# Transposes two steps behind the scores instead of three, value products three instead of four

### What is the reference?

```python
q = (x @ Wq).reshape(b, s, H, K)
k = (x @ Wk).reshape(b, s, H, K)
v = (x @ Wv).reshape(b, s, H, D)
scores = jnp.einsum('bqhk,bshk->hbqs', q, k) / np.sqrt(K)
scores = jnp.where(scores == 0, -1e9, scores)
att = jax.nn.softmax(scores, axis=-1)
o = jnp.einsum('hbqs,bshd->bqhd', att, v).reshape(b, s, H * D)
o = o @ Wo + bo
y = o + x
...            # layer norm of y, added to h; layer norm of h; router and experts
```

### What does the change do?

`LAG` goes from 3 to 2. With it the transposes of step g are issued behind the scores of step g + 2 instead of g + 3, and the value products of step g behind the transposes of step g + 1 in PE's step g + 3 instead of g + 4. ScalarE's copies of the transposes into `pT` move in the same way, and there is one step less at the end. The projections, the router's work and everything on VectorE and GpSimd keep the steps that they have.

```diff
@@ -1377,7 +1377,7 @@
                 down(i, s)
 
 
-LAG = 3
+LAG = 2
```

### Where does the old version spend its time?

How to read it: one execution, slowest core, us unless ns; L and a number is a source line. 1 busy time by engine, 2 the same in 40 slices (tenths; PEclk the granted TensorE clock), 3 DMA queues, 4 the chain that set the end, 5 groups by cost and what they waited for, 6 DMA issues and landing times.

```text
span 608.6 us, 13438 instructions
## 1 busy us (share of the span) xinstructions
PE 543.3 (89%) x4058; PEld 503.4 (83%) x4059; DVE 443.4 (73%) x1337; ACT 379.5 (62%) x892; POOL 282.9 (46%) x497
## 2 busy tenths in 40 slices
PE   4796479999999999999999999999999998168994
PEld 4795348899899998998999989999999998168873
DVE  0415776778788888788888888879998885546662
ACT  3103357777777877777777777777776774235551
POOL 3013213444556545555555555565666654424333
PEclk9557598999999999999999999999999999579998
DMA  9900139971101101101110110111921100031000
GB/s 251 197 0 0 34 94 237 248 172 36 35 16 31 41 19 23 39 19 23 41 36 6 41 36 9 36 41 31 315 48 39 36 6 6 12 94 49 18 23 10
DMA packets 41629, 37.20 MB, mean 61 GB/s; under 512 B 3733, under 2 KB 33151, under 8 KB 41436
## 3 DMA queue, kind: packets, MB, share of 16 engines
q1 hardware_dynamic: 30748, 21.59, 14.1%
q0 software_dynamic: 8128, 13.51, 9.9%
q10 hardware_dynamic: 2688, 1.32, 1.0%
HBM read 12.90 MB, written 13.60 MB: 44 GB/s over the span
## 4 chain that ended last, share of the span: by engine, by line
PE 62%; issue 14%; DVE 11%; ACT 4%; DMA 3%; POOL 3%; DVEq 1%; ACTq 1%; POOLq 0%
PE O L1270 22%; PE PT L1257 11%; PE SL L1239 11%; PE Q L1223 5%; PE SL L1351 3%; DMA h_row<-in_txt_dram 3%; PE Q L1209 2%; PE Q L1201 2%; PE O L1361 2%; ACT QS L433 1%; ACT pT L487 1%; DVE ones_r L779 1%; DVE score L929 1%; DVEq L1051 1%; POOL out_dram L713 1%
## 5 line engine op out<-in xcount | busy, mean ns | idle before, releaser
L682 POOL TENSOR_SCALAR pn<-prob,rden 128x577 f32<-128x577 f32 x160 | 120.3, 752 | 193.4 <-DVE rden L913 190.7
L481 ACT ACTIVATE prob<-score,rmax 128x577 f32<-128x577 f32 x160 | 124.6, 779 | 73.1 <-DVE rmax L929 72.4
L920 DVE TENSOR_SCALAR zero_mark<-SL 128x577 f32<-128x577 f32 x160 | 121.3, 758 | 47.7 <-PE SL L1239 45.0
L929 DVE CUSTOM_DVE_ANT_0 score<-SL,zero_mark 128x577 f32<-128x577 f32 x160 | 121.1, 757 | 14.6 <-DVE zero_mark L920 9.4
L487 ACT ACTIVATE pT<-PT 128x640 f32<-128x640 f32 x160 | 112.3, 702 | 20.5 <-PE PT L1257 16.7
L1257 PE MATMUL PT<-ident,pn 128*128 128x128 f32 (+1 forms) x800 | 116.3, 276 | 4.5 <-ACT pT L487 4.5
L1270 PEld LDWEIGHTS O<-stage,pT 128*128 128x128 f32 (+1 forms) x800 | 97.5, 192 | 9.6 <-issue 9.6
L1270 PE MATMUL O<-stage,pT 128*128 128x128 f32 (+1 forms) x800 | 102.6, 275 | 0.0
L1270 PE MATMUL O<-V,pT 128*128 128x128 f32 (+1 forms) x800 | 102.2, 275 | 0.0
L1270 PEld LDWEIGHTS O<-V,pT 128*128 128x128 f32 (+1 forms) x800 | 96.3, 192 | 4.8 <-issue 4.8
L1257 PEld LDWEIGHTS PT<-ident,pn 128*128 128x128 f32 (+1 forms) x800 | 93.6, 142 | 7.2 <-ACT pT L487 6.9
(11 more groups left out here) (177 smaller groups left out, 897.9 us busy)
## 6 DMA issues: line engine op xcount, KB each, us to landing
QX<-QS POOLq DMA_DIRECT2D x80, 128.0 KB, 2.3
rows_by_expert<-blank SPq DMA_DIRECT2D x8, 660.0 KB, 5.4
rows_by_expert<-blank SPq DMA_DIRECT2D x8, 594.0 KB, 5.4
stage<-in_x_dram SPq DMA_DIRECT2D x12, 196.0 KB
stage<-in_L_ffn_W_dram SPq DMA_DIRECT2D x1, 2048.0 KB, 10.1
stage<-in_L_tok_W_dram SPq DMA_DIRECT2D x1, 1176.0 KB, 6.0
V<-rows_by_expert SPq DMA_DIRECT2D x17, 66.0 KB, 2.2
h_row<-in_txt_dram ACTq DMA_DIRECT2D x4, 256.0 KB, 13.8
```

The lines of the kernel that those rows point to most:

```text
L481: nc.scalar.activation(prob[:, g % 2, :], score[:, g % 2, :], ACT.Exp, bias=rmax[:, g % 2:g % 2 + 1], scale=-1.0, accum_out=den[:, g % 2:g ...
L682: nc.gpsimd.tensor_scalar(pn[:, m % 2, 0:S], prob[:, m % 2, :], rden[:, m % 2:m % 2 + 1], 1.0, ALU.mult, ALU.mult).then_inc(p_normed, 1)
L920: nc.vector.tensor_scalar(zero_mark[:, :], slots[g % 2][:, AT:AT + S], 0.0, -1e9 * K ** 0.5, ALU.is_equal, ALU.mult).then_inc(z_done, 1)
L929: nc.vector.tensor_tensor_reduce(score[:, g % 2, :], slots[g % 2][:, AT:AT + S], zero_mark[:, :], -(K ** -0.5), 3e38, ALU.add, ALU.min, rm ...
```

### What were the times without the change?

| | |
|---|---|
| time, median of 3 runs | 611.2 us |
| lowest and highest of the 3 | 609.85 and 913.17 us |
| profiled execution, its own time | 610.25 us |
| span of its trace | 608.6 us |
| PE busy | 543.3 us (89%) |
| DVE busy | 443.4 us (73%) |
| ACT busy | 379.5 us (62%) |
| POOL busy | 282.9 us (46%) |
| mean granted PE clock | 0.931 of full speed |
| chain that ended last | PE 62%, issue 14%, DVE 11% |

### What happened to the run time?

New time over old: 1.101, so slower.

The changed kernel took 670.98 us (median of 4 runs, 670.25 to 673.53), the kernel before 610.53 us (4 runs, 608.84 to 913.17). The ratio is 1.101, with a 95% interval of 1.096 to 1.105. One run of the kernel before, at 913.17 us, lies far outside the others; the median counts it, the ratio leaves it out.

What follows compares the result with a forecast made beforehand. The prediction took TensorE to set the attention's pace. To 611.2 us it added 38 us of residual waits and 2 us for the softmax, about 651 us, with 650 likeliest and a range of 641 to 660 us.

Steps and rivals of the forecast that it cites:

- which wait would come, and how long: Attention: TensorE's value products in step h = 3 wait 2.0 us for VectorE's residual, in 19 rows, 38 us.
- TensorE sets the pace and can't catch up: Attention: TensorE, busy 99.08 of 100 us, sets the pace; time it is made to wait is lost.
- the wait costs its own length and nothing else: Attention: the sum counted each residual wait at 2.0 us, 38 us in all, with no term for the clock.
- the price of two steps for the softmax: Attention transposes: probabilities ready only 0.3 us ahead, at times missed in VectorE's fullest steps; 2 us in all.
- the second term: Attention transposes: waits for probabilities with two steps for the softmax, estimated at 2 us in all.
- Its reason: Why 650 us was likeliest rather than about 651: the wait should absorb a little of other idle time.
- The way in which it might have ended not slower: TensorE's records overstate its busy time, so it runs ahead again after waits; near 612 us; within 2% had chance 0.03.

### Why was the prediction right on the waits and wrong on the size?

**The main cause, outright.** Moving the value products one step forward put a row's first ones ahead of VectorE's residual, which stayed in its step h = 4 and has to empty the same PSUM bank first. TensorE, which was busy 97.9% of the attention, stood still 37.1 us in 19 waits, and the clock that it lost behind 11 of them cost some 16.5 us more. With the residual alone moved one step forward as well, the changed kernel went from 670.98 to 622.76 us; with the residual left where it was and the waits filled with transposes that nobody reads, it took 654.06 us.

The time comes apart along the three kernels:

| step | time | difference |
|---|---|---|
| changed kernel | 670.98 us | |
| the same, waits filled, clock at 1.00 | 654.06 us | 16.9 us: nearly all the half clock |
| no filler, residual one step earlier | 622.76 us | 31.3 us: the waits for it |
| kernel before | 610.27 us | 12.5 us: lag of two, and the 5.7 us left of those waits |

**Right: which wait would come, and how long.** The prediction read it off the rows of before: the residual ends 2.0 us after the place that the value products would take, in each of 19 rows, 38 us. Measured: 1.95 us each in the mean, 37.1 us. It was right too that TensorE sets the pace and can't catch up. A late residual put alone into the kernel before, with its lag of three, gave 27.6 us of waits and 29.6 us of time.

**Wrong: that the wait costs its own length and nothing else.** This is the step that failed. The sum took it for given that TensorE's granted clock would stay at 1.00. In the changed kernel it fell to half behind 11 of the 19 waits, 0.96 in the mean over the attention. Against the kernel with the residual moved, which has the same lag at clock 1.00, the same matmuls of the attention were busy 450.16 instead of 433.17 us, 17.0 us more. With the waits filled instead, the rows in which the clock had fallen got shorter by some 16.5 us. The term was missing from the sum, and it is some 17 of the 21 us between the 650 us that were forecast and 670.98 us.

**Too small: the price of two steps for the softmax.** The prediction gave it 2 us. The waits for the probabilities were 8.7 us, in few places: 0.7 us once at the start, about 0.5 us in step h = 0 of nine rows of the first three images, 0.5 to 0.9 us in step h = 7 in the last image. In the first three images VectorE puts the choice of the expert and the layer norm's addition to h ahead of the reciprocal there. In the changed kernel:

```profile
303.93 0.76 DVE L920 TENSOR_SCALAR zero_mark<-SL 128x577 f32<-128x577 f32 x1
304.60 0.28 DVE L857 TENSOR_SCALAR hot<-order,best,valid 128x8 fp32r<-128x8 f32 x1
304.79 0.34 DVE L824 SCALAR_TENSOR_TENSOR h_row<-scaled,stat,h_row 128x128 f32<-128x128 f32 x1
305.06 0.15 DVE L913 RECIPROCAL rden<-den 128x1 f32<-128x1 f32 x1
305.44 0.75 POOL L682 TENSOR_SCALAR pn<-prob,rden 128x577 f32<-128x577 f32 x1 [2.79 <-DVE rden L913]
306.24 0.76 PE L1257 MATMUL PT<-ident,pn 128*128 128x128 f32 x5 [0.49 <-POOL pn L682]
```

Against that, the small waits of the kernel before, mostly for the copy out of the transposes' bank, went down from 7.7 to 2.2 us, by 5.5 us. So idle time grew by 37.1 + 8.7 - 5.5 = 40.3 us, which is what the windows show. That the 38 + 2 us of the forecast come so near to it is luck: the second term was too small by 6.7 us, and a relief of 5.5 us stood against it that the forecast put at 1 us. Its reason was wrong as well: it had the wait for the residual absorb other idle time. In the kernel with the lag of three and the late residual the small waits were still 7.4 us; in the one with the lag of two and the early residual they were the same 2.2 us. The relief comes with the shorter lag. In the kernel with the residual moved TensorE's busy time is 4.6 us above before at the same clock of 1.00. That is likely the last matmul ahead of each wait, whose end no other matmul then covers; the 2.5 us of the kernel with the lag of three and the late residual, which has fewer new waits, would fit. This part is argued from the records, and no run isolates it. It is what most of the other 4 of the 21 us would be.

**The way in which it might have ended not slower** was that TensorE catches up after each wait. It doesn't: with the residual made late in the kernel before, behind whose waits the clock never fell, 27.6 us of waits made the kernel 29.6 us longer.

### What carries over to other kernels?

A step number that shifts one engine's work in a software pipeline has to be followed to every place on other engines that is tied to a fixed step. Here one VectorE instruction, pinned to h = 4, was worth 48 of 60 us. When a stall is put on an engine that was busy without a break, its price is its length and what the clock does behind it: look whether the same matmul takes longer after the stall, and compare busy times, which waits alone changed little here (2.5 us for 19 of them). A filler for the engine tells the two apart in one run, and comparing row by row shows what part of its gain is the clock's.

### What did the runs show of the hardware?

Idle stretches of 1.93 to 2.10 us, once per row of some 25 us, in an otherwise busy attention, were enough for the granted clock to fall to its half in 11 of 18 cases; behind the nineteenth, of 1.49 us, it didn't fall. In the kernel with the late residual at the long lag, it fell behind none of 19 idle stretches of 1.37 to 1.60 us. With 1.47 us of each longer wait filled, it stayed at 1.00 as well. Why it fell behind 11 of the long waits and not behind the 7 others, which were as long, was not tried.

Nor is the length of one wait all that counts. Rounded over the whole attention the clock of the kernel before is 1.00, but early in it there are waits of 1.25, 0.51 and 1.46 us within 6 us, the last of them ahead of 90.86 us, and then the clock is at its half:

```profile
90.86 1.23 PE L1201 MATMUL Q<-xT_all,WkS 128*128 128x290 f32 x2 [1.46 <-DVE QS L899]
```

```profile
91.00:94.40 3.40, 3.40 (x14) 3.10 (x15) 2.58 (x7) 2.25 (x6) 0.90 (x3) 0.50 1.09 267
```

The kernel with the late residual at the long lag has the same waits and the same fall there. The three with the lag of two have other waits at that place, and no fall.

It was unexpected, too, that 228 more matmuls that compute nothing made the changed kernel 2.5% faster (654.06 against 670.98 us).
